# Six local layers of a transformer run as one sequence of 192 units, instead of a loop of six layers

### Which function is being tuned?

```python
def attn_layer(x, Wqkv, qs, ksc, Wo):
    q, k, v = jnp.split(x @ Wqkv, 3, -1)
    ...
    q = l2norm(q) * qs
    k = l2norm(k) * ksc
    q = q * cos * scale + rotate_half(q) * sin * scale
    k = k * cos * inv + rotate_half(k) * sin * inv
    out = local_attention(q, k, v)      # softmax over a window's keys
    return out.transpose(0, 2, 1, 3).reshape(b, n, INNER) @ Wo

def ffn_layer(x, g, bln, W1, b1, W2, b2):
    xn = (x - mu) / jnp.sqrt(var + 1e-05) * g + bln
    a, gate = jnp.split(xn @ W1 + b1, 2, -1)
    return a * jax.nn.gelu(gate, approximate=False) @ W2 + b2

for i in range(DEPTH):                  # 6; shift_tokens moves half the features by one token
    x = attn_layer(shift_tokens(x), Wqkv[i], q_scale[i], k_scale[i], Wo[i]) + x
    x = ffn_layer(shift_tokens(x), ln_g[i], ln_b[i], W1[i], b1[i], W2[i], b2[i]) + x
```

### Which lines change?

The six layers become one straight sequence of 192 units. The feed-forward part of a sequence is spread over eight steps of later units (j = 0 to 7), on one accumulator bank (WIDE). Its variances ride as four more columns in the unit's root; its three gelus come together at j = 5 between two loads of function tables; the gate half of the product is copied out of the bank by VectorE. The token shifts move from VectorE copies to transfers. The weights and rotary tables of two layers are held in turn; the probabilities have two buffers; the norm of queries and keys is cut in two halves. Of the diff, the buffers, the new functions and the orders:

```diff
...
+    W = [m.slab(2, 3)[:, 0:width], m.annex[:, 0:width]]
+    for_attention = [a[:, 0:attention_width] for a in W]
+    for_forward = [a[:, attention_width:width] for a in W]
...
+    tables = [a.rearrange("p (t k d) -> p t k d", t=4, k=4) for a in (m.slab(5)[:, 1024:2048], m.weights[:, 4352:5376])]
...
-    with nc.Fori(0, F1_LAYERS) as layer:
-        local_layer(nc, m, ins, layer, w, for_attention, for_forward, angles, tables, shifted, qT, hA, hB)
+    local_layers(nc, m, ins, w, scale_tables, for_attention, for_forward, tables, shifted, hA, hB)
...
+    own_half = [m.slab(15)[:, 1024 + HALF_ROW * part:1024 + HALF_ROW * part + HALF_ROW] for part in range(2)]
+    spare_half = [m.slab(2, 3)[:, 3 * TOK - HALF_ROW:3 * TOK], m.slab(8, 2)[:, 2 * TOK - HALF_ROW:2 * TOK]]
+    probs = [[a.rearrange("p (n k) -> p n k", n=GROUPED // 2) for a in halves] for halves in (own_half, spare_half)]
...
+    sums, logs, grown, root = (small[:, 20 * i:20 * i + 20] for i in range(4))
...
+    QK = [ps[:, i, :].rearrange("p (h d) -> p h d", d=HD1) for i in range(2)]
...
+    V, CT, OUT, WIDE = ps[:, 2, :], ps[:, 2, :], ps[:, 4, 4 * KEYS:4 * KEYS + P], ps[:, 3, :]
...
+    moved_on, cen, sq = (behind_a[:, 512 * n:512 * n + 512] for n in range(3))
+    normal = moved_on
+    hidden = [behind_b[:, 512 * c:512 * c + 512] for c in range(3)]
+    ROOT_STEPS, MAX_STEPS = 4, 2
+    U, STEPS = ALL_UNITS, ALL_UNITS + 14
...
+    def forward_at(i):
+
+        f, j = divmod(i - 14, 8)
+        return (f, j) if 0 <= f < FORWARDS else (None, None)
...
+            def shift(f):
+                b = f % BATCH
+                sp.wait_ge(resid_done, 4 * f + 4)
+                if f >= 1:
+                    sp.wait_ge(up_product, 3 * f)
+                for rows, start in ((slice(0, 64), 1), (slice(64, P), 0)):
+                    sp.dma_start(moved_on[rows, :], hB[rows, b, start:start + SEQ]).then_inc(shift_done, 16)
...
+            def shift_result(f):
+                b = f % BATCH
+                sp.wait_ge(down_added, f + 1)
+                for rows, start in ((slice(0, 64), 1), (slice(64, P), 0)):
+                    sp.dma_start(shifted[rows, b, REACH:STRIP], hA[rows, b, start:start + SEQ]).then_inc(shifted_in, 16)
...
+            for u in range(U):
                 b, t, half = place(u)
+                layer, n = divmod(u, UNITS)
+                if n == 10 and layer + 1 < F1_LAYERS:
+                    if layer >= 1:
+                        sp.wait_ge(out_product, UNITS // 2 * layer)
+                    sp.dma_start(for_attention[(layer + 1) % 2], ins["F1A"][layer + 1]).then_inc(attention_loaded[(layer + 1) % 2], 16)
+                if n == 14 and layer + 1 < F1_LAYERS:
+                    if layer >= 1:
+                        sp.wait_ge(down_added, BATCH * layer)
+                    sp.dma_start(for_forward[(layer + 1) % 2], ins["F1F"][layer + 1]).then_inc(forward_loaded[(layer + 1) % 2], 16)
                 sp.wait_ge(v_copied, u + 1)
+                if u >= 10 and (u - 10) % 8 == 0:
+                    shift((u - 10) // 8)
+                if u >= 18 and (u - 18) % 8 == 0 and (u - 18) // 8 < FORWARDS - BATCH:
+                    shift_result((u - 18) // 8)
...
+            for f in range((U - 10) // 8 + 1, FORWARDS):
+                shift(f)
...
+                    if u >= 1:
+                        pe.wait_ge(unit_normed, 2 * u - 1 + i)
+                    nc.tensor.matmul(ps[:, i, :], tokens, w(layer, name, 512 * half, 512), start=True, stop=True).then_inc(qk_product, 1)
...
+                if u >= 2:
+                    pe.wait_ge(context_copied, u - 1)
...
+                if u >= 5 and u % 2 == 1:
+                    pe.wait_ge(resid_done, (u - 4) // 2 + 1)
...
+                pe.wait_ge(probs_ready, 2 * u + part + 1)
...
+                pe.wait_ge(v_copied, min(u + 2, U))
...
+                pe.wait_ge(masked_step, MAX_STEPS * min(u + 3, U - 1) + 1)
...
+            def centre(f):
+                pe.wait_ge(shift_done, 32 * (f + 1))
+                if f >= 1:
+                    pe.wait_ge(down_added, f)
+                nc.tensor.matmul(WIDE, m.centre, moved_on, start=True, stop=True).then_inc(centred, 1)
...
+            def variance(f):
+                pe.wait_ge(centre_squared, f + 1)
+                pe.wait_ge(cen_copied, f + 1)
                 for t in range(4):
...
+            def spread(f):
+                pe.wait_ge(root_step, roots_until(8 * f + 16, 2))
                 for t in range(4):
...
+                    last = nc.tensor.matmul(WIDE[:, t * P:t * P + P], root_column, m.ident, start=True, stop=True)
...
+            def up_gate(f, c):
+                pe.wait_ge(biased, f + 1)
+                if c:
+                    pe.wait_ge(gate_taken, 3 * f + c)
...
+                nc.tensor.matmul(WIDE[0:rows, :], w(f // BATCH, "up", (3 + c) * P, rows), normal, start=True, stop=True).then_inc(gate_product, 1)
...
+            def up(f, c):
+                pe.wait_ge(gate_taken, 3 * f + 3)
...
+                nc.tensor.matmul(WIDE[0:rows, :], w(f // BATCH, "up", c * P, rows), normal, start=True, stop=True).then_inc(up_product, 1)
...
+                    last = nc.tensor.matmul(WIDE, w(f // BATCH, "down", c * P, P, rows), hidden[c][0:rows, :], start=(c == 0), stop=(c == 2))
...
+            for i in range(STEPS):
+                f, j = forward_at(i)
+                if i < U:
                     project(i)
+                if 0 <= i - 2 < U:
                     turn_queries(i - 2)
+                if 0 <= i - 4 < U:
+                    turn_probs(i - 4, 0)
+                if 0 <= i - 5 < U:
                     weigh(i - 5)
+                if 0 <= i - 2 < U:
                     turn_keys(i - 2)
+                if j == 1:
+                    variance(f)
+                if j == 4:
+                    up_gate(f, 1)
+                if j == 6:
+                    up(f, 1)
+                if 0 <= i - 4 < U:
+                    turn_probs(i - 4, 1)
+                if 0 <= i - 6 < U and i % 2 == 1:
                     project_out(i - 6)
+                if j == 7:
+                    down(f)
+                if 0 <= i - 2 < U:
                     score(i - 2)
+                if 0 <= i - 3 < U:
                     values(i - 3)
+                if j == 0:
+                    centre(f)
+                if j == 2:
+                    spread(f)
+                if j == 3:
+                    up_gate(f, 0)
+                if j == 4:
+                    up_gate(f, 2)
+                if j == 5:
+                    up(f, 0)
+                if j == 6:
+                    up(f, 2)
...
+            def square(u, side):
+                act.wait_ge(qk_product, 2 * u + side + 1)
                 if u >= 1:
...
+            def root_of_sum(i):
+                at, e = columns(i), root_event(i)
+                if i < U:
+                    act.wait_ge(root_step, ROOT_STEPS * i + 2)
+                if at.stop == 20:
+                    act.wait_ge(folded, forward_at(i)[0] + 1)
...
+                    act.wait_ge(inverted, u)
+                if u >= 2:
+                    act.wait_ge(pT_product, 2 * (u - 1))
...
+            def gelu(f, c):
+                rows = FF1_ROWS[c]
+                act.wait_ge(gate_taken, 3 * f + c + 1)
+                nc.scalar.activation(hidden[c][0:rows, :], hidden[c][0:rows, :], ACT.Gelu,
+                                     bias=w(f // BATCH, "b_up", 3 + c, 1, rows)).then_inc(gelu_done, 1)
...
+            for i in range(STEPS):
+                f, j = forward_at(i)
+                if 0 <= i - 4 < U:
+                    copy_values(i - 4)
+                if i < U:
+                    square(i, 0)
+                    square(i, 1)
+                if 0 <= i - 2 < U:
                     copy_queries(i - 2)
+                if i < U or j == 2:
                     root_of_sum(i)
+                if j == 1:
+                    square_centred(f)
+                if j == 3:
+                    bias(f)
+                if 0 <= i - 4 < U:
                     copy_probs(i - 4, 0)
+                if 0 <= i - 2 < U:
                     copy_keys(i - 2)
+                if 0 <= i - 5 < U:
                     copy_context(i - 5)
+                if 0 <= i - 4 < U:
+                    copy_probs(i - 4, 1)
+                if 0 <= i - 3 < U:
                     exponential(i - 3)
+                if j == 5:
                     nc.scalar.preload_act_table_set("gelu_and_others")
+                    for c in range(3):
+                        gelu(f, c)
+                    if f < FORWARDS - 1:
+                        nc.scalar.preload_act_table_set("natural_log_exp_and_others")
...
+                    dve.wait_ge(probs_ready, 2 * u)
...
+                if layer_of(u) >= 1:
+                    dve.wait_ge(down_added, BATCH * (layer_of(u) - 1) + b + 1)
...
+            def fold_variances(f):
+                dve.wait_ge(var_ready, f + 1)
```

(232 more changed lines are left out.)

293 lines of the change are left out of this document (44 added, 249 removed).

### What did one profiled run look like?

The page is one execution under the profiler, slowest core; times in us unless marked ns, Lnnn a source line. Parts: engine busy times, 40 slices in busy tenths (PEclk is TensorE's granted clock), DMA queues, the critical chain, the costliest instruction groups (busy, mean ns, idle before and its releaser), DMA issues. The chain is left out here.

```text
span 4985.8 us, 82317 instructions
## 1 busy us (share of the span) xinstructions
PE 3738.3 (75%) x28548; PEld 2328.2 (47%) x28548; DVE 3129.8 (63%) x7286; ACT 2555.8 (51%) x7024; POOL 2273.3 (46%) x1665
## 2 busy tenths in 40 slices
PE   5288788798788789788868667855555655587998
PEld 2166466466466466465353442333333333354665
DVE  5777476476575575574262634499999999822222
ACT  2189499498497597696122221233333333335443
POOL 0177277276375474573231210177777777600001
PEclk8599899899899899899587788755555555567898
DMA  0011111111111011111000000000000000000000
GB/s 18 28 42 48 37 46 46 36 47 48 35 47 59 24 47 53 31 47 46 11 1 10 1 26 0 0 1 1 1 1 1 1 1 1 1 8 15 9 1 9
DMA packets 48664, 110.11 MB, mean 22 GB/s; under 512 B 8944, under 2 KB 9200, under 8 KB 46704
## 3 DMA queue, kind: packets, MB, share of 16 engines
q1 hardware_dynamic: 48240, 104.66, 6.8%
HBM read 31.23 MB, written 1.05 MB: 6 GB/s over the span
## 5 line engine op out<-in xcount | busy, mean ns | idle before, releaser
L1079 POOL TENSOR_TENSOR slabs<-slabs 128x512 f32<-128x512 f32 x768 | 953.1, 1273 | 241.6 <-DVE slabs L950 186.4
L1647 PE MATMUL psum<-constants,slabs 128*128 128x128 f32 x1264 | 328.5, 417 | 470.7 <-POOL slabs L1847 470.3
L1844 POOL TENSOR_SCALAR slabs<-slabs 128x512 f32<-128x512 f32 x256 | 502.2, 1962 | 336.9 <-DVE slabs L1800 336.9
L853 ACT ACTIVATE slabs<-slabs 128x96 f32<-128x96 f32 x1536 | 552.7, 361 | 20.3 <-PE psum L664 13.7
L93 POOL TENSOR_TENSOR slabs<-slabs,constants 128x4 f32<-128x4 f32 (+4 forms) x66 | 85.8, 1300 | 984.6 <-DVE slabs L2365 525.8
L1709 ACT ACTIVATE slabs<-slabs 128x512 f32<-128x512 f32 x316 | 211.7, 719 | 619.3 <-DVE slabs L1821 619.3
L617 PE MATMUL psum<-slabs 128*128 128x512 f32 x768 | 409.4, 660 | 128.1 <-DVE slabs L950 63.3
L1068 POOL TENSOR_TENSOR slabs<-slabs 128x768 f32<-128x768 f32 x192 | 282.4, 1471 | 481.3 <-DVE slabs L925 481.3
L1647 PEld LDWEIGHTS psum<-constants,slabs 128*128 128x128 f32 x1264 | 219.2, 210 | 582.2 <-POOL slabs L1847 544.3
L1800 DVE MAX8 slabs<-annex 128x8 f32<-128x272 f32 x1024 | 394.7, 425 | 0.1
L935 DVE TENSOR_REDUCE slabs<-slabs 128x16 f32<-128x1024 f32 x192 | 234.2, 1220 | 232.3 <-ACT slabs L804 232.3
(11 more groups left out here) (392 smaller groups left out, 8321.0 us busy)
## 6 DMA issues: line engine op xcount, KB each, us to landing
slabs<-slabs SPq DMA_DIRECT2D x192, 192.0 KB, 2.5
slabs<-slabs SPq DMA_DIRECT2D x192, 128.0 KB, 2.5
slabs<-F1A SPq DMA_DIRECT2D x7, 2176.0 KB, 8.9
slabs<-slabs SPq DMA_DIRECT2D x144, 64.0 KB, 2.1
slabs<-F1F SPq DMA_DIRECT2D x6, 580.5 KB, 4.3
slabs<-S SPq DMA_DIRECT2D x4, 645.0 KB, 5.7
weights<-M SPq DMA_DIRECT2D x1, 2184.0 KB, 9.5
weights<-R SPq DMA_DIRECT2D x2, 1079.5 KB, 5.1
```

The source lines that it names most:

```text
L853: last = nc.scalar.activation(probs[:, n, :], masked[:, n, :], ACT.Exp, bias=shifts[:, n:n + 1], accum_out=denom[:, n:n + 1])
L1079: nc.gpsimd.tensor_tensor(out[:, at, :], normed[u % 2][:, at, :], table, ALU.mult).then_inc(rope_done, 1)
L1647: last = nc.tensor.transpose(ps[:, 4 + n % 2, k * P:k * P + P], probs[j][:, k * P:k * P + P], m.ident)
L1844: nc.gpsimd.tensor_scalar(kept[n % 2], scores[slot], tops[:, slot, TOPK - 1:TOPK], None, ALU.is_ge).then_inc(kept_ready, 1)
```

### What were the times without the change?

| what | value |
|---|---|
| median of the runs (lowest to highest) | 4989.62 us (4980.78 to 4992.27) |
| profiled execution: its own time, its span | 4987.68 us, 4985.8 us |
| granted TensorE clock, mean of the span | 0.792 of full speed |
| busy in the span: PE, DVE, ACT, POOL | 75%, 63%, 51%, 46% |
| local layers, from the first load of feed-forward weights to the last | 223.8 to 2007.1 us, six loads |

### What happened to the run time?

New time over old: 0.992, so faster.

The change takes 4947.73 us against 4988.77 (medians of four runs each): a ratio of 0.992, 95% interval 0.9908 to 0.9932. It is faster, by 41 us where about 335 were forecast.

A forecast was written before the change was run, and what follows sets the result against it. Neither PE (8.7 us a unit) nor ACT (8.2) alone was to set the step, near 9.15 us: 192 units make 1757, with fill and last feed-forward about 1815 against 2150, hence 4655 us, between 4585 and 4745.

The forecast's parts named there:

- the forecast of 4655: Whole kernel: 4655 us expected, between 4585 and 4745, a gain of about 335 us; faster by over 0.2% with 0.95.
- The drain, feed-forward and refill of each layer: Rest of each round outside 30 units, some 80 to 95 us with the barrier; the change takes it away, five times fully.
- The way to be slower: PE without pauses granted 0.75 clock instead of 0.97: 8.7 us a unit become 11.3, kernel about 5060 us; slower had 0.04.
- the units keep their 8.24 us: Local-layer units: 30 of a round's 32 take 247.2 us, 8.24 each, the base to which feed-forward work is added.
- lies between, near 9.15 us: Likely step with feed-forward: between PE's own need of 8.7 us and 9.65 with no idle time filled.
- the 9.65: Unit time with feed-forward if nothing of the present idle time were filled: 9.65 us.
- The idle tenth: In present units PE and ACT are busy about 7.3 and 7.4 us, each some nine tenths full, neither alone setting the step.
- partly smoothed: Gelu burst (about 4.6 us on ACT) and down product fall on single steps and are only partly smoothed.

### Why was the prediction wrong?

**The main cause.** The change moved the output product of each tile (1.95 us of PE, in every second unit), in PE's order, from ahead of the second half of the probabilities to behind it. Ahead, it ran while PE waited for ACT, 1.59 us in a unit without the product; behind, it stands on the loop that leads from ACT's copy of the probabilities over PE's scores and projection back to ACT. Moved back alone, it took 122 us off, to 4826 us. The same move made in the kernel before cost 211 us. The change had also put ACT's copy of the second half ahead of its exponentials. With this put back as well, the kernel took 4789 us: the two orders are 159 of the 293 us that the forecast of 4655 missed.

**What was right.** The drain, feed-forward and refill of each layer, 80 to 95 us, do go away, and a faster kernel was forecast. The way to be slower, a lower clock for a PE without pauses, did not come: 0.97 was granted in the long stretch, as before. With both orders back and no loads of function tables, PE was busy for 94% of the time from 400 to 1900 us and was granted 1.00. What the mean hides went the other way: where the change made PE wait, short stretches at half clock followed, worth some 55 us; with the orders back they are gone from those steps.

**The step that failed first:** that the units keep their 8.24 us (8.35 and 8.32 in turn, read one by one) and only the feed-forward's work is added. Units without any feed-forward took 8.97 us in the change, 7.36 and 10.57 in turn. With both orders back they took 8.29, no more than before, so on balance nothing else in the change lengthened them. The sum went by the work of each engine and never asked where in a step each wait is; the moved lines stood in the diff.

**The step that failed next:** that a unit with feed-forward "lies between, near 9.15 us", because each engine was only nine tenths full. With both orders back a unit takes 8.29 us without feed-forward and 9.80 with it: 1.51 more, not 0.91, and above the 9.65 that was taken for the case in which no idle time is filled. 0.6 us over 192 units is 115 us, most of what is left of the gap (134).

The idle tenth was not room: with the orders back and no feed-forward yet, ACT is busy 70.6 of 75 us and waits 0.39 us a step. Of the 12.1 us that the feed-forward adds to eight units, 7.9 lie in two: the one that waits for the three gelus between their two table loads (13.57 us) and the one with the down product (10.94). The forecast had these "partly smoothed". At full clock the two take 7.2 us more than a pair of units without feed-forward, about what these gelus and loads last on ACT (4.5) and the down product on PE (2.7) together. That both are paid almost whole is read from these lengths; how the rest divides between PE's products and ACT's passes was not taken apart. Leaving out the table loads took 65 us off, 2.73 for each pair: 1.96 where the clock is full, the rest the half clock that followed PE's wait for the burst.

On the loads, the Trainium skill ("ScalarE: Activation LUTs", What ACT_TABLE_LOAD costs) gives 1283 ns for a load and about 1380 ns of drain with it. The load agrees with the trace. The drain does not show here: in the change the first load begins 0.02 us behind the last exponential, and the first gelu right behind the load:

```profile
748.99 0.19 ACT L902 ACTIVATION_READ_ACCUMULATOR slabs<-slabs 128x1 f32 x1
749.20 1.28 ACT L948 ACT_TABLE_LOAD   x1
750.49 1.95 ACT L918 ACTIVATE slabs<-slabs,annex 128x512 f32<-128x512 f32 x3
```

### What carries over to other kernels?

When several engines run a pipeline in a fixed order, look for the loop that closes once a step (here ACT's probabilities, PE's scores and projection, ACT's squares) and ask of each moved line whether it lies in a wait of its engine or behind one. The output product was free inside PE's wait; just behind it, the kernel before paid 2.2 us for each 1.95 us of it, the change 1.3. Orders on two engines belong together: PE's put back alone returned 122 us, ACT's alone 20, both 159. Do not take the idle share of a nearly full engine for room; name the wait that new work would fill.

### What was not expected of the hardware?

The missing drain: two changes of the function table in the middle of a busy pipeline cost 1.96 us of a step at full clock with the orders back, less than the two loads last (1.28 us each). And the granted clock, 0.97 on the mean, was made of full clock and short stretches at half clock behind waits of PE; a wait of 3.18 us was followed by such a stretch in some steps and not in others.
